# Masks made ahead of the layer norm, and two entries of VectorE's order exchanged, in an attention and mixture-of-experts kernel

### What is the reference?

```python
def _L0_attn_ref(x, query_mat, key_mat, value_mat, linear_m1):   # H, DK = 16, 64; C = 128
    q = jnp.einsum('btc,chd->bhtd', x, query_mat)
    k = jnp.einsum('btc,chd->bhtd', x, key_mat)
    v = jnp.einsum('btc,chd->bhtd', x, value_mat)
    w = jnp.einsum('bhtd,bhzd->bhtz', q, k) * d_k ** 0.5
    w = jax.nn.softmax(jnp.where(causal, w, -jnp.inf), axis=-1)
    o = jnp.einsum('bhtz,bhzd->bhtd', w, v)
    return jnp.einsum('btc,cz->btz', o_of_all_heads, linear_m1)

def _L0_ffn_ref(x, ...):                                         # E = 31, K = 3
    shared = _gelu(x @ ws1 + bs1) @ ws2 + bs2
    aff = jax.nn.softmax(x @ Wr + br, axis=-1)
    vals, idx = jax.lax.top_k(aff, K)
    ...                                                          # the gated sum over the chosen experts
    return shared + routed + x

xn = _layernorm(x, axis=-1)
x = x + _L0_attn_ref(xn, ...) + _L0_ffn_ref(xn, ...)             # x: 4 x 1024 x 128
```

### What was edited?

The load of the other core's bias goes from the fourth to the first place among the loads that ScalarE's queue issues. The masks are made on VectorE before the statistics of x instead of behind the low parts of x. In VectorE's order, the second row of maxima of pair 0, `m30.0`, changes places with the affinities, `af`. One filler matmul of 512 columns ahead of the router's matmuls on TensorE is left out. The four orders are long lists; only the start of VectorE's is changed, and it alone is shown, cut short.

```diff
--- before.py
+++ after.py
@@ -36,7 +36,7 @@
 
-DVE_ORDER = """mk lka.0 lkb.0 lq.0 gl sh m31.0 af m30.0 ch m21.0 m20.0 ci i3.0 m11.0 m10.0 of i2.0 og pl m1.0 i1.0 pm m0.0 lkb.1 ...
+DVE_ORDER = """lka.0 lkb.0 lq.0 gl sh m31.0 m30.0 af ch m21.0 m20.0 ci i3.0 m11.0 m10.0 of i2.0 og pl m1.0 i1.0 pm m0.0 lkb.1 ...
 
 
@@ -843,7 +843,6 @@
                 if kind == "o":
                     project_out(pair)
                 if kind == "lg":
-                    keep_busy(1, BANK)
                     route()
                 if kind == "rk":
                     rank()
@@ -862,11 +861,11 @@
 
         @block.scalar
         def _(act):
+            act.dma_start(other[:, :], other_bias).then_inc(other_in, DMA)
             act.dma_start(x_sb[:, SLOTS:KT, :], x[:, SLOTS:KT, :]).then_inc(x_in[1], DMA)
             load_weights(act, 0)
             act.wait_ge(wr_zero, 2)
             act.dma_start(br_rows[:, 0:E], br.rearrange("(a e) -> a e", a=1).to_broadcast([P, E])).then_inc(br_in, DMA)
-            act.dma_start(other[:, :], other_bias).then_inc(other_in, DMA)
             for n in range(2, 4):
                 load_weights(act, n)
 
@@ -1216,6 +1215,19 @@
                         chain(last)
                 last.then_inc(combined_made, 1)
 
+            def make_masks():
+                dve.wait_ge(other_in, DMA)
+                dve.wait_ge(places_made, 3)
+                dve.wait_ge(rows_marked, 2)
+                dve.wait_ge(mask_zeroed, 2)
+                nc.vector.tensor_scalar(key_at[:, :, 1, :], key_at[:, :, 1, :], other[:, 0:1], None, ALU.add).then_inc(mask_made, 1)
+                dve.wait_ge(mask_made, 1)
+                for odd in range(2):
+                    nc.vector.tensor_scalar(masks[odd][:, T - 2 * P:T].rearrange("p (b two c) -> p b two c", two=2, c=HALF),
+                                            key_at[:, :, :, :] if odd else key_at[:, ::-1, :, :],
+                                            row_at_p[:, odd:odd + 1], NEG, ALU.is_gt, ALU.mult).then_inc(mask_made, 1)
+                dve.wait_ge(mask_made, 3)
+
             for odd in range(2):
                 nc.vector.memset(masks[odd][:, :], 0.0).then_inc(mask_zeroed, 1)
             dve.wait_ge(places_made, 1)
@@ -1223,6 +1235,7 @@
             dve.wait_ge(rows_marked, 1)
             nc.vector.scalar_tensor_tensor(out=row_at_p[:, 0:1], in0=row_at_p[:, 1:2], scalar=float(HALF), in1=row_at_p[:, 0:1],
                                            op0=ALU.add, op1=ALU.add).then_inc(rows_marked, 1)
+            make_masks()
             statistics(0)
             variances(0)
             statistics(1)
@@ -1235,24 +1248,9 @@
             dve.wait_ge(wr_rounded, 1)
             nc.vector.tensor_tensor(wr_low[:, :], wr_raw[:, :], wr_high[:, :].bitcast(F32), ALU.subtract).then_inc(wr_split, 1)
             low_x(1)
-            def make_masks():
-
-                dve.wait_ge(other_in, DMA)
-                dve.wait_ge(places_made, 3)
-                dve.wait_ge(rows_marked, 2)
-                dve.wait_ge(mask_zeroed, 2)
-                nc.vector.tensor_scalar(key_at[:, :, 1, :], key_at[:, :, 1, :], other[:, 0:1], None, ALU.add).then_inc(mask_made, 1)
-                dve.wait_ge(mask_made, 1)
-                for odd in range(2):
-                    nc.vector.tensor_scalar(masks[odd][:, T - 2 * P:T].rearrange("p (b two c) -> p b two c", two=2, c=HALF),
-                                            key_at[:, :, :, :] if odd else key_at[:, ::-1, :, :],
-                                            row_at_p[:, odd:odd + 1], NEG, ALU.is_gt, ALU.mult).then_inc(mask_made, 1)
-                dve.wait_ge(mask_made, 3)
 
             added = None
             for kind, n, pair in DVE_PROGRAM:
-                if kind == "mk":
-                    make_masks()
                 if kind in ("lka", "lq", "lkb"):
                     low_part(kind[1:], pair)
                 if kind == "ve":
```

More of the change, by code:

```diff
@@ L38 @@
 ACT_ORDER = """hka.0 hkb.0 hq.0 rw2 rw3 eg ve13 ve12 x31.0 ve7 ve0 ve6 x30.0 ve1 ve14 ve11 x21.0 ve9 x20.0 ve10 x10.0 x11.0 ve15 hkb.1 ve4 ve5 x1.0 ve8 ve2 e5.0 ve3 x0.0 e0.0 hka.1 hq.1 wr e4.0 x31.1 x30.1 e7.0 x21.1 ge x20.1 x11.1 c.0 x10.1 hq.2 hkb.2 e0.1 hka.2 e1.1 e2.1 e4.1 x0.1 x1.1 g0 x30.2 x31.2 x20.2 x21.2 e7.1 x1.2 x0.2 x11.2 hq.3 xe2 hka.3 hkb.3 x10.2 g1 e8.2 c.1 g2 ye1 g3 x31.3 x30.3 x21.3 x20.3 x10.3 x1.3 x11.3 c.2 x0.3 hkb.4 hq.4 e5.3 e0.3 hka.4 e8.3 e4.3 g4 x31.4 e7.3 x30.4 x20.4 x21.4 x10.4 x11.4 ye4 x0.4 hka.5 x1.4 xe7 hq.5 e2.4 c.3 hkb.5 e8.4 g5 g6 g7 x31.5 x30.5 x21.5 x20.5 xe8 xe9 x10.5 x0.5 x1.5 x11.5 g8 e0.5 hka.6 e4.5 c.4 xe11 hkb.6 ye7 hq.6 ye8 g9 e3.5 g10 g11 x30.6 x31.6 ye11 x20.6 x21.6 x1.6 x11.6 e7.5 x10.6 hka.7 e3.6 x0.6 hkb.7 hq.7 e4.6 e5.6 c.5 x30.7 x31.7 e2.6 x20.7 x21.7 e6.6 e7.6 x11.7 x0.7 x10.7 c.6 e5.7 e2.7 e3.7 e1.7 e4.7 x1.7 e6.7 e7.7 e8.7 c.7"""
-DVE_ORDER = """mk lka.0 lkb.0 lq.0 gl sh m31.0 af m30.0 ch m21.0 m20.0 ci i3.0 m11.0 m10.0 of i2.0 og pl m1.0 i1.0 pm m0.0 lkb.1 i0.0 e1.0 e3.0 lq.1 lka.1 e8.0 e2.0 m31.1 m30.1 e6.0 i3.1 m21.1 m20.1 m10.1 i2.1 m11.1 m0.1 m1.1 w.0 xe0 i1.1 e5.1 e3.1 lq.2 lkb.2 lka.2 i0.1 e8.1 m30.2 m31.2 m20.2 m21.2 i3.2 e6.1 i2.2 m0.2 m1.2 m11.2 m10.2 ye0 i0.2 d.0 xe1 e2.2 e0.2 i1.2 e4.2 lq.3 lkb.3 e5.2 lka.3 e3.2 e1.2 m30.3 xe3 m31.3 w.1 e7.2 m20.3 m21.3 m0.3 e6.2 i3.3 m10.3 i2.3 m1.3 m11.3 ye2 d.1 i1.3 w.2 xe4 lkb.4 lq.4 e1.3 i0.3 lka.4 e3.3 e2.3 m31.4 m30.4 ye3 e6.3 m21.4 m20.4 d.2 i3.4 m11.4 i2.4 m0.4 xe5 m10.4 m1.4 xe6 e0.4 i1.4 e1.4 lka.5 e3.4 e5.4 lq.5 lkb.5 e4.4 i0.4 w.3 m31.5 m30.5 ye5 e6.4 m21.5 m20.5 e7.4 i3.5 i2.5 m10.5 m1.5 m0.5 m11.5 i0.5 i1.5 ye6 xe10 d.3 e2.5 lka.6 e5.5 w.4 e1.5 lq.6 e8.5 lkb.6 m30.6 m31.6 e6.5 ye9 ye10 m20.6 i3.6 m21.6 i2.6 m1.6 m11.6 m0.6 m10.6 i1.6 d.4 e0.6 i0.6 lq.7 lkb.7 lka.7 w.5 e1.6 m30.7 m31.7 e8.6 i3.7 m20.7 m21.7 i2.7 m0.7 m11.7 d.5 m10.7 i1.7 e0.7 w.6 m1.7 i0.7 d.6 cm w.7 ac d.7"""
@@ new lines @@
+DVE_ORDER = """lka.0 lkb.0 lq.0 gl sh m31.0 m30.0 af ch m21.0 m20.0 ci i3.0 m11.0 m10.0 of i2.0 og pl m1.0 i1.0 pm m0.0 lkb.1 i0.0 e1.0 e3.0 lq.1 lka.1 e8.0 e2.0 m31.1 m30.1 e6.0 i3.1 m21.1 m20.1 m10.1 i2.1 m11.1 m0.1 m1.1 w.0 xe0 i1.1 e5.1 e3.1 lq.2 lkb.2 lka.2 i0.1 e8.1 m30.2 m31.2 m20.2 m21.2 i3.2 e6.1 i2.2 m0.2 m1.2 m11.2 m10.2 ye0 i0.2 d.0 xe1 e2.2 e0.2 i1.2 e4.2 lq.3 lkb.3 e5.2 lka.3 e3.2 e1.2 m30.3 xe3 m31.3 w.1 e7.2 m20.3 m21.3 m0.3 e6.2 i3.3 m10.3 i2.3 m1.3 m11.3 ye2 d.1 i1.3 w.2 xe4 lkb.4 lq.4 e1.3 i0.3 lka.4 e3.3 e2.3 m31.4 m30.4 ye3 e6.3 m21.4 m20.4 d.2 i3.4 m11.4 i2.4 m0.4 xe5 m10.4 m1.4 xe6 e0.4 i1.4 e1.4 lka.5 e3.4 e5.4 lq.5 lkb.5 e4.4 i0.4 w.3 m31.5 m30.5 ye5 e6.4 m21.5 m20.5 e7.4 i3.5 i2.5 m10.5 m1.5 m0.5 m11.5 i0.5 i1.5 ye6 xe10 d.3 e2.5 lka.6 e5.5 w.4 e1.5 lq.6 e8.5 lkb.6 m30.6 m31.6 e6.5 ye9 ye10 m20.6 i3.6 m21.6 i2.6 m1.6 m11.6 m0.6 m10.6 i1.6 d.4 e0.6 i0.6 lq.7 lkb.7 lka.7 w.5 e1.6 m30.7 m31.7 e8.6 i3.7 m20.7 m21.7 i2.7 m0.7 m11.7 d.5 m10.7 i1.7 e0.7 w.6 m1.7 i0.7 d.6 cm w.7 ac d.7"""
```

### What does the profiler show before the change?

One profiled execution on the slowest core, in us unless ns is written; L12 is line 12 of the kernel. 1 busy time (PEld: TensorE's weight loads), 2 busy tenths in 40 slices (PEclk: granted clock), 3 DMA queues, 4 the chain that ended last, 5 costly groups with the idle time before them and its releaser, 6 DMA issues.

```text
span 188.8 us, 4144 instructions; the slowest of 8 cores (187.4 to 188.8 us)
## 1 busy us (share of the span) xinstructions
PE 177.3 (94%) x1481; PEld 137.8 (73%) x1482; DVE 136.8 (72%) x349; ACT 138.9 (74%) x304; POOL 115.8 (61%) x167
## 2 busy tenths in 40 slices
PE   6679899999989999999999999999999999898982
PEld 2458667776767878896887888868898778576761
DVE  2789999988667687786868769764494955765474
ACT  2467979957869969299896779898968978187640
POOL 8358919599988584103951785509950288889820
PEclk9999999999999999999999999999999999999999
DMA  4540999880001157042450613161232311110101
GB/s 130 159 163 10 363 219 279 227 239 14 28 28 31 31 167 215 10 84 87 99 185 0 168 58 84 31 173 50 83 80 90 119 37 31 40 33 16 31 14 56
DMA packets 9172, 18.69 MB, mean 99 GB/s; under 512 B 1728, under 2 KB 3680, under 8 KB 8896
## 3 DMA queue, kind: packets, MB, share of 16 engines
q1 hardware_dynamic: 6848, 14.40, 26.8%
q0 software_dynamic: 1296, 3.02, 5.5%
q10 hardware_dynamic: 1008, 1.00, 1.6%
HBM read 11.87 MB, written 6.55 MB: 98 GB/s over the span
## 4 chain that ended last, share of the span: by engine, by line
PE 53%; POOL 24%; DVE 10%; issue 6%; DMA 3%; ACT 2%; POOLq 0%; DVEq 0%; ACTq 0%
PE ring L694 12%; PE scores L683 11%; POOL probs L531 10%; PE o_ps L721 8%; POOL w_ring L562 6%; PE ring L790 6%; PE ring L803 5%; DVE probs L1059 3%; POOL xs L546 3%; PE ring L777 3%; POOL probs L525 3%; DMA x_sb<-x 3%; PE scores L648 1%; PE scores L649 1%; PE scores L653 1%
## 5 line engine op out<-in xcount | busy, mean ns | idle before, releaser
L531 POOL TENSOR_SCALAR probs<-probs,row_inv 128x1024 f32<-128x1024 f32 (+3 forms) x64 | 49.0, 772 | 39.5 <-DVE row_inv L1064 37.7
L923 ACT ACTIVATE probs<-probs,neg_max 128x512 f32<-128x512 f32 (+3 forms) x64 | 52.5, 821 | 13.0 <-DVE neg_max L1059 12.3
L1059 DVE CUSTOM_DVE_ANT_0 probs<-scores,mask 128x256 f32<-128x256 f32 (+3 forms) x64 | 50.6, 820 | 13.5 <-PE scores L683 13.4
L694 PE MATMUL ring<-ident,probs 128*128 128x128 f32 x288 | 38.8, 276 | 1.5 <-POOL probs L531 1.3
L694 PEld LDWEIGHTS ring<-ident,probs 128*128 128x128 f32 x288 | 32.1, 141 | 7.3 <-POOL probs L531 2.8
L683 PE MATMUL scores<-k_parts,q_parts 64*128 64x512 f32 (+1 forms) x288 | 34.9, 372 | 2.1 <-DVE neg_max L1059 1.8
L721 PE MATMUL o_ps<-turned,v_all 128*64 128x256 f32 (+2 forms) x448 | 35.6, 308 | 0.0
L721 PEld LDWEIGHTS o_ps<-turned,v_all 128*64 128x64 f32 x448 | 24.2, 137 | 11.2 <-issue 4.3
L683 PEld LDWEIGHTS scores<-k_parts,q_parts 64*128 64x128 f32 x288 | 23.3, 184 | 10.6 <-DVE neg_max L1059 4.8
L1068 DVE COPY turned<-ring 128x512 f32<-128x512 f32 x37 | 24.9, 686 | 8.1 <-PE ring L694 7.5
L895 ACT ACTIVATE turned<-ring 128x512 f32<-128x512 f32 x35 | 19.7, 595 | 8.8 <-PE ring L694 8.8
(11 more groups left out here) (151 smaller groups left out, 269.6 us busy)
## 6 DMA issues: line engine op xcount, KB each, us to landing
w_ring<-w SPq DMA_DIRECT2D x7, 514.0 KB, 6.4
tokens<-xs SPq DMA_DIRECT2D x10, 256.0 KB, 3.9
xs<-w_ring SPq DMA_DIRECT2D x2, 1024.0 KB, 10.0
ys<-xn SPq DMA_DIRECT2D x7, 256.0 KB, 2.5
ys<-third_result SPq DMA_DIRECT2D x3, 256.0 KB, 3.0
xs<-w_ring SPq DMA_DIRECT2D x1, 640.0 KB, 13.7
w_raw<-wv ACTq DMA_DIRECT2D x2, 256.0 KB, 9.6
w_raw<-wm SPq DMA_DIRECT2D x1, 512.0 KB, 4.6
```

Source lines behind the costliest of these rows:

```text
L531: nc.gpsimd.tensor_scalar(at, at, inv, 1.0, ALU.mult, ALU.mult).then_inc(scaled, 1)
L694: last = nc.tensor.transpose(bank(*key)[:, b * P:(b + 1) * P], tile, ident[:, :])
L923: nc.scalar.activation(at, at, ACT.Exp, bias=neg_max[:, pair % 2, i:i + 1], scale=-1.0, accum_out=row_sum[:, pair % 2, i:i + 1]).then_inc( ...
L1059: nc.vector.tensor_tensor_reduce(probs_of(s, h), score_bank(s, h), masks[s % 2][:, T - width:T], -1.0, -2 * NEG, ALU.add, ALU.min, neg_max ...
```

### How fast was the old version?

| | before |
|---|---|
| median of three runs | 191.55 us |
| the profiled execution, its own time | 190.51 us |
| its span on the slowest core | 188.8 us |
| PE, busy share of the span | 94% |
| ACT | 74% |
| DVE | 72% |
| POOL | 61% |

### What happened to the run time?

Change in run time: +0.74%.

| | before | after |
|---|---|---|
| median | 191.27 us (7 runs, 191.03 to 192.09) | 192.48 us (7 runs, 192.30 to 193.47) |
| ratio to before | 1 | 1.0074, 95% interval 1.0054 to 1.0095 |
| the profiled execution | 190.51 us | 192.48 us |
| spans of the eight cores | 187.4 to 188.8 us | 188.6 to 190.7 us |

The change made the kernel slower by 0.74%. The forecast was 191.4 us, with 192.2 us as its upper bound.

The account below looks back on a forecast made before the run. Stage ends follow VectorE, then PE, 94% busy, with GpSimd's subtractions as a second pin. From 191.55 us it took 0.1 us at the scores and 0 to 0.1 us from quieter VectorE: 191.4 us, range 190.5 to 192.2 us.

Parts of the forecast that it names:

- the sum itself: Whole kernel: 0.1 us at the scores, 0 to 0.1 us from a quieter VectorE, so 191.55 - 0.15 = 191.4 us.
- The late bias: Front: bias lands late or holds back x; masks ending 0.8 us behind 5.54 us give 192.4 us; slower by over 0.5%: 0.12.
- About 0.1 us of the work taken away survives, at the start of the first scores: First scores: of 1.6 us taken out, about 0.1 us survives, since the first router matmul waits for GpSimd's copy.
- the first router matmul and the logits do not wait for the masks: Router: its first matmul, ahead of the logits VectorE needs, waits for GpSimd's copy of the own rows, not for VectorE.
- The filler only fills a wait: Ahead of the router on PE: the filler matmul fills part of the wait for GpSimd's copy; the router does not await it.
- The cast of the chosen places held by GpSimd: VectorE's 0.57 us cast ends just after GpSimd's subtraction of weights, still at about 23.66 us; the next maxima start there.
- the exchange of the second maxima with the affinities worth nothing: Pair 0: second scores about 0.8 us sooner, then PE waits as much longer before the third, whose maxima start no sooner.
- PE's wait of 0.77 us ahead of the second scores: PE, pair 0: this wait goes, so the second scores come about 0.8 us sooner, but PE waits as much before the third.
- The bias holding back x: Front: the bias may hold back x, on which the whole front waits until 5.54 us; part of the slower case, 192.4 us.

### Why was the prediction wrong?

The forecast was no change, 191.4 us with 190.5 to 192.2 us as the range, and 192.48 us was measured, a ratio of 1.0074. The main cause is that VectorE, with the masks put ahead of the statistics of x, waits there for the bias that the masks need, and the bias lands no earlier than x. So the 1.0 us of work on the masks, which was moved into idle time, stands between the landing of x and its statistics. On core 0 the first half of x had landed at 4.8 us and the bias of 0.5 KB at 5.0 us, 4.2 us after its issue; the masks ended at 5.96 us, and the statistics started at 6.00 us instead of 5.54. Over the eight cores the second half of the statistics started 0.73 us later in the mean. On the cores whose granted clock stayed up, the span ended 181.9 to 182.2 us behind that start, before and after alike, so the delay is carried to the end whole. With the masks still early but the bias left out of them the kernel took 191.66 us (ratio 1.0025, 0.9998 to 1.0052), and with the masks put back behind the low parts of x 191.75 us (1.0021, 0.9999 to 1.0042). Either way some 0.5 of the 0.74% goes, about 0.9 us, and the second half of the statistics starts 0.85 and 1.0 us earlier than in the changed kernel.

- **The step that failed** is the sum itself: it priced the masks only where they left, at 0.1 us of gain, and had no term for where they went. In effect it took them to be done before x lands. The late bias was named as the strongest way to a slower kernel, at 192.4 us, but it was given a chance of 0.12 and a range that ended below it. That 192.4 us lies within 0.1 us of the median is partly luck: 0.8 us was added to 191.55 us, and the median of before came out at 191.27 us, 1.2 us under the changed kernel's. The trace of before gave ground for more: there too the first transfers landed 4.5 to 4.9 us after their issue, the router's 15.5 KB as late as x's 256 KB, so nothing in it spoke for a small load at the head of the queue landing early, and some 0.9 us of work on VectorE was to follow it (0.5 KB is the bias, in its old place):

```profile
x_sb<-x SPq DMA_DIRECT2D x1, 256.0 KB, 4.7
x_sb<-x ACTq DMA_DIRECT2D x1, 256.0 KB, 4.9
...
wr_raw<-wr SPq DMA_DIRECT2D x1, 15.5 KB, 4.5
...
other<-other_bias ACTq DMA_DIRECT2D x1, 0.5 KB, 8.4
```

- **"About 0.1 us of the work taken away survives, at the start of the first scores"**: on core 2, counted from the start of the second statistics, the first scores of pair 0 (row block 3) did start 0.17 us sooner, but the third (block 1) started where they had. The forecast had itself found what holds the third scores, a subtraction of GpSimd beside VectorE's cast, and should not have carried the 0.1 us past it into the sum. That the first router matmul and the logits do not wait for the masks was right.
- **"The filler only fills a wait"**: right for the time. Left out alone, the kernel took 191.31 us (0.9994, 0.9972 to 1.0017); put back into the changed kernel, it still took 192.53 us (1.0067). What the forecast did not see is that without it more cores lose clock behind the router.
- **The cast of the chosen places held by GpSimd, and the exchange of the second maxima with the affinities worth nothing**: shown. With the exchange alone the kernel took 191.22 us, a ratio of 1.0009 (0.9991 to 1.0026). The cast of the chosen places went from 0.57 to 1.72 us and ended 0.04 us behind GpSimd's subtraction of weights. Where it ran after that subtraction was over, it took 0.18 us (core 5 of the kernel with only the filler left out). What the forecast overlooked is that the affinities had been beside a subtraction too: they went from 1.43 to 0.29 us, which the cast's longer time took back. PE's wait of 0.77 us ahead of the second scores became one of 0.94 us ahead of the third.
- **The bias holding back x**: did not happen to the first half, which landed earlier. With the bias loaded first, alone, the first statistics started at 4.4 us in the mean instead of 4.96. The second half was then waited for on four of the eight cores, but the second statistics still started earlier in the mean, at 5.9 us instead of 6.16, and the kernel took 191.01 us (0.9997, 0.9984 to 1.0010).

Open is the rest, some 0.2%. Both runs without the wait for the bias stand 0.2% above before, each with an interval that touches 1, and each of the other three edits alone measured within 0.1% of it. The clock is a candidate that was not tested by itself: over the executions that the ratios count, of these two kernels, 41 of 72 and 53 of 80 cores had a mean granted clock under 0.993, against 93 of 216 in the kernel before beside them, and in the first of the two such cores ended 0.9 us later in the mean than those at 0.998 or more. In the profiled execution after, the slowest core, core 0, had a second loss: its clock fell to the lower level from 11 to 15 us, after PE had been idle for 2.47 us instead of 1.69, and its span ended 1.4 us further behind the statistics than on cores with a full clock. That the longer idle time brought the clock down is argued from this one core: its idle time was the longest before that work in any of the 64 core traces, but another core of the same execution was idle for 2.34 us and kept its clock, and no run changed the idle time alone.

### What carries over to other kernels?

Work moved into an idle stretch is free only if all its inputs are there: ask for the landing time of each, however small the load, and compare it with that of what the engine has to do next. In an engine's fixed order, a step that waits for a DMA holds everything behind it; put it behind the first step that is urgent, not ahead of it. And when an edit removes a wait on an engine, look for the next thing that fixes when its steps can end, here an operation of another engine, and carry no gain past it.

### What did the runs show of the hardware?

- **Size hardly told in the landing of a first load.** The 0.5 KB took 3.5 to 4.5 us from issue to landing at the head of its queue (3.5, 3.9, 4.2, 4.5 and 4.5 us on the slowest cores of five profiles), and x's 256 KB, issued beside it on the other queue, 3.3 to 4.4 us. At the fourth place it took 8.4 to 9.0 us in the other three.
- **VectorE's mask operations took longer beside a memset of GpSimd**: 2.20 to 2.21 us for two, on all eight cores of the run with the masks early but without the bias, where they took 0.61 us in the changed kernel with GpSimd idle. In the kernel before, beside two casts of GpSimd, they took 1.31 us. That the memset is the reason is argued from the times: their first can't have ended before the memset did, at 3.88 us, if it was held as the cast was; the merged row does not tell the two apart.
- **The clock fell behind the router's short matmuls more often without the filler.** Over the eight profiles, 12 of 32 cores had a granted clock under 0.98 between 15 and 21 us without it and 2 of 32 with it. Where it fell it went to 0.50, the lower level. PE had been busy before, with the router's matmuls of 32 columns, as cores 3, 6 and 7 of the changed kernel show. The kernel's time did not show it. It is set by the slowest core, and over all executions that the ratios count the difference is smaller: 40 of 80 cores had a mean clock under 0.993 with only the filler left out, and 93 of 216 in the kernel before beside it, with at least one such core in each execution of both.
- **A stretch at 0.81.** With the masks put back, the four cores 0 to 3 had this mean clock from 23 to 27 us; this is core 0, in the columns of the tables by stretch above:

```profile
23.00:25.00 2.00, 1.36 (x6) 0.81 1.16 266
25.00:27.00 2.00, 1.97 (x10) 0.81 0.99 172
```

The Trainium skill, "TensorE: Matmul & The Clock Gate", section "Seeing it yourself", tells of a limiter of the whole die at 13/16, which is 0.81, and that fits four cores of one die at once. The section also says that it takes the whole die and holds while the load lasts, and that does not fit. Here the clock was back at 1 by 28 us with PE still busy. In the run with the filler put back only cores 2 and 3 showed 0.81 there, and in the run with the masks early but without the bias only cores 0 and 1. The stretch cost little: cores 0 and 1 with the masks put back ended 182.3 and 182.2 us behind their second statistics, against 181.9 to 182.2 us at a full clock.
